# One decoder layer on one core: shared-expert tiles placed beside the routing, experts that gather rows by token and add into the result

### What is the reference?

```python
xf = layernorm(x).reshape(-1, 256)                    # 4096 rows
xn = layernorm(xf) * ln_scale + ln_bias
probs = softmax(xn @ gate_w.T)                        # 8 experts
tk_probs, tk_idx = top_k(probs, 2)
tk_probs = tk_probs / (sum(tk_probs) + 1e-5)
w = sum(tk_probs[..., None] * onehot(tk_idx), axis=1) # (4096, 8), two nonzero in a row
out = swiglu(xf, sWg, sWu, sWd)                       # the shared expert, all rows
for e in range(8):
    out = out + w[:, e:e+1] * swiglu(xf, Wg[e], Wu[e], Wd[e])
x = x + out
# swiglu(x, wg, wu, wd) = (silu(x @ wg) * (x @ wu)) @ wd, inner width 512
```

### Which lines change?

- The shared weights are loaded, split and kept from the start of the cross attention on. There, SyncE also stores every tile of `XF` to DRAM (`xf_rows`), and the last 8 tiles of `X` to `acc`.
- phase_early runs the first 24 shared tiles. The routing's VectorE chain is cut into chunks, one after each tile step. The experts' gate and up weights are loaded at its start and split one expert at a time at later steps. GpSimd scatters, by 64 indirect DMAs, only (weight, row number), 8 bytes, to each slot (`slot_rows`), and reads the list back. Each finished tile of `X` is stored to `acc`. The down weights are loaded after the routing.
- phase_experts gathers its rows from `xf_rows` by row number (indirect), scales the result with the slot's weight, and adds it into `acc` by an indirect DMA with an add; each such DMA waits for the one before to have landed.
- phase_late runs the last 8 shared tiles, adds them to `acc`'s rows, and copies the rest of `acc` to the output from DRAM to DRAM.

```diff
@@ phase_attention, GpSimd @@
-            pool.dma_start(xs.rearrange("(t p) d -> p t d", p=P), zero[:, :, :].to_broadcast([P, NTM, D])).then_inc(xs_cleared, 16)
+            for rows in (T["xf_rows"], T["acc"]):
+                pool.dma_start(rows[NT * P:, :], zero[:, 0, :]).then_inc(spare_cleared, 16)
...
@@ phase_cross, SyncE, GpSimd, ScalarE @@
+            for n, (w, raw) in enumerate(zip(("sWg", "sWu", "sWd"), T["shared_raw"])):
+                sp.dma_start(raw[:, :, :], T[w].rearrange("(k p) n -> p k n", p=P)).then_inc(shared_in, 16)
...
+            def keep(i):
+                sp.wait_ge(xf_done, i + 1)
+                sp.dma_start(T["xf_rows"][i * P:(i + 1) * P, :], XF[:, i, :]).then_inc(kept, 16)
+                if i >= EARLY_TILES:
+                    sp.dma_start(T["acc"][i * P:(i + 1) * P, :], X[:, i, :]).then_inc(kept, 16)
+            for i in range(NT + L_XF):
+                if i < NT:
+                    load(i)
+                for b in (2, 3):
+                    if i == (b - 1) * TB + 3:
+                        load_products(b)
+                if i >= L_XF:
+                    keep(i - L_XF)
...
+            for n, (high, low) in enumerate(T["shared_split"]):
+                pool.wait_ge(shared_high, n + 1)
+                pool.tensor_tensor(low[:, :, :], T["shared_raw"][n][:, :, :], high[:, :, :], ALU.subtract).then_inc(shared_low, 1)
+                pool.wait_ge(shared_low, n + 1)
...
+            act.wait_ge(shared_in, 16 * 3)
+            for n, (high, low) in enumerate(T["shared_split"]):
+                act.activation(high[:, :, :], T["shared_raw"][n][:, :, :], ACT.Copy).then_inc(shared_high, 1)
...
@@ shared_tiles replaces shared_half: the same tile work; plain loops, one bank for psY, x read in place @@
+def shared_tiles(nc, ctx, T, tag, n, base, high_base, x_of, x_ready, beside, result):
...
+    def tensor(pe):
+        for s in range(steps):
+            beside["tensor"](pe, s)
...
+            i = s - 2
+            if 0 <= i < n:
+                pe.wait_ge(ht_in, base + i + 1)
+                if i:
+                    pe.wait_ge(y_in, base + i)
+                for k in range(KF):
+                    for a, b in PRODUCTS:
+                        mm = pe.matmul(psY[:, 0, 0:D], HT[a][:, i % 2, k, :], wd[b][:, k, :], start=(k == 0 and (a, b) == PRODUCTS[0]),
+                                       stop=(k == KF - 1 and (a, b) == PRODUCTS[-1]))
+                mm.then_inc(y_done, 1)
...
@@ phase_early replaces phase_route and phase_scatter @@
+SPLIT_ORDER = [7, 6, 0, 1, 2, 3, 4, 5]
+def split_step(x):
+    return min(max(10 + 2 * SPLIT_ORDER.index(x), 4 * x + 7 if 4 * x < EARLY_TILES else 0), EARLY_TILES + 2)
...
+        def route(dve):
+            n = [0]
+            def link(ins):
+                n[0] += 1
+                ins.then_inc(step_done, 1)
+                dve.wait_ge(step_done, n[0])
+            dve.wait_ge(const, 4)
+            link(dve.tensor_reduce(top[:, :], LG[:, :, :], axis=AX.X, op=ALU.max))
+            dve.tensor_tensor(ex[:, :, :], LG[:, :, :], over_e(top[:, :]), ALU.subtract).then_inc(max_off, 1)
+            yield
...
+                if shift in (2, 8):
+                    yield
+                a, shift = 1 - a, 2 * shift
...
+            link(dve.tensor_copy(slot_i[:, :, :], slot_of[:, :, :]))
+            link(dve.tensor_scalar(slot_i[:, :, :], slot_i[:, :, :], P.bit_length() - 1, None, ALU.logical_shift_right))
+            link(dve.tensor_copy(slot_tile[:, :, :], slot_i[:, :, :]))
+            link(dve.tensor_scalar(slot_of[:, :, :], slot_of[:, :, :], float(NTM), None, ALU.mult))
+            link(dve.scalar_tensor_tensor(slot_of[:, :, :], slot_tile[:, :, :], float(1 - P * NTM), slot_of[:, :, :], ALU.mult, ALU.add))
+            dve.tensor_copy(POS[:, :, :], slot_of[:, :, :]).then_inc(slots_done, 1)
+            yield
...
+        def vector_beside(dve, s):
+            next(chain, None)
+            for x in SPLIT_ORDER:
+                if split_step(x) == s:
+                    for n, (w, high, low) in enumerate(T["split"]):
+                        dve.wait_ge(w_high, 2 * SPLIT_ORDER.index(x) + n + 1)
+                        dve.tensor_tensor(low[:, x, :, :], w[:, x, :, :], high[:, x, :, :], ALU.subtract).then_inc(w_low, 1)
+        def scalar_beside(act, s):
+            if s == 0:
+                act.wait_ge(max_off, 1)
+                act.activation(ex[:, :, :], ex[:, :, :], ACT.Exp).then_inc(exp_done, 1)
+            for x in SPLIT_ORDER:
+                if split_step(x) == s:
+                    act.wait_ge(w_in[SPLIT_ORDER.index(x) // 2], 64)
+                    if 4 * x < EARLY_TILES:
+                        act.wait_ge(kept[x], 16 * 4)
+                        act.wait_ge(t_done, 4 * x + 4)
+                    for w, high, low in T["split"]:
+                        act.activation(high[:, x, :, :], w[:, x, :, :], ACT.Copy).then_inc(w_high, 1)
+        def tensor_beside(pe, s):
+            if s == 6:
+                pe.wait_ge(const, 2)
+                pe.wait_ge(chosen_done, 1)
+                flat = both[:, :, :].rearrange("p t e -> p (t e)")
+                pe.matmul(ps[:, 0, :, :].rearrange("p t e -> p (t e)"), before[:, :], flat, start=True, stop=True)
+                pe.matmul(ps[:, 1, :, :].rearrange("p t e -> p (t e)"), ones[:, :], flat, start=True, stop=True).then_inc(counted, 1)
...
+            for x in SPLIT_ORDER:
+                for name in ("Wg", "Wu"):
+                    sp.dma_start(T[name.upper()][:, x, :, :], T[name][x, :, :].rearrange("(k p) n -> p k n", p=P)).then_inc(w_in[SPLIT_ORDER.index(x) // 2], 16)
+            for i in range(EARLY_TILES):
+                if i == EARLY_TILES - 2:
+                    sp.wait_ge(slots_in, 16)
+                    sp.wait_ge(slots_done, 2)
+                    for x in range(NE):
+                        sp.dma_start(T["WD"][:, x, :, :], T["Wd"][x, :, :].rearrange("(k p) n -> p k n", p=P)).then_inc(wd_in, 16)
+                sp.wait_ge(y_in, i + 1)
+                sp.dma_start(acc[i * P:(i + 1) * P, :], X[:, i, :]).then_inc(kept[i // 4], 16)
...
+            rows = slot_rows.rearrange("(p t) c -> p t c", p=P)
+            pool.dma_start(rows, spare[:, :, :]).then_inc(slots_in, 16)
+            pool.wait_ge(slots_in, 16)
+            pool.wait_ge(slots_done, 1)
+            for t in range(NT):
+                for c in range(TOP):
+                    pool.indirect_dma_start(out=slot_rows, out_offset=bass.IndirectOffsetOnAxis(ap=POS[:, c, t:t + 1], axis=0),
+                                            in_=own[:, c, t, :], in_offset=None).then_inc(scattered, 16)
+            pool.wait_ge(scattered, 16 * TOP * NT)
+            pool.dma_start(slots[:, :, :], rows).then_inc(slots_in, 16)
+            pool.wait_ge(slots_in, 32)
+            pool.tensor_copy(tokens[:, :], slots[:, :, 1]).then_inc(spare_set, 1)
+            pool.wait_ge(spare_set, 3 + TOP)
...
@@ phase_experts @@
+            def gather(i):
+                if i >= 2:
+                    pool.wait_ge(t_done, base + i - 1)
+                pool.indirect_dma_start(out=xt[:, i % 2, :], out_offset=None, in_=xf_rows,
+                                        in_offset=bass.IndirectOffsetOnAxis(ap=tokens[:, i:i + 1], axis=0)).then_inc(x_in[i % 2], 16)
+            def add(i):
+                pool.wait_ge(y_in, base + i + 1)
+                if i:
+                    pool.wait_ge(added, 16 * i)
+                pool.indirect_dma_start(out=acc, out_offset=bass.IndirectOffsetOnAxis(ap=tokens[:, i:i + 1], axis=0),
+                                        in_=yt[:, i % 2, :], in_offset=None, compute_op=ALU.add).then_inc(added, 16)
+            gather(0)
+            for i in range(NTM + 2):
+                if i + 1 < NTM:
+                    gather(i + 1)
+                if i >= 2:
+                    add(i - 2)
+            pool.wait_ge(added, 16 * NTM)
             for e in range(2):
-                pool.wait_ge(y_out[e], 16 * (NTM // 2))
+                pool.wait_ge(x_in[e], 16 * (NTM // 2))
...
-                        dve.wait_ge(y_out[e], at(i - e, 8, 0))
-                    dve.tensor_copy(yt[:, e, :], psY[:, e, 0:D]).then_inc(y_in, 1)
+                        dve.wait_ge(added, at(i, 16, -16))
+                    dve.tensor_scalar(yt[:, e, :], psY[:, e, 0:D], slots[:, bass.ds(i, 1), 0], None, ALU.mult).then_inc(y_in, 1)
...
-            act.wait_ge(T["experts_in"], 16 * 3 * NE)
-            for x in range(NE):
-                for w, high, low in SPLIT:
-                    act.activation(high[:, x, :, :], w[:, x, :, :], ACT.Copy).then_inc(w_high, 1)
...
@@ phase_late replaces phase_combine @@
+        def add_to_acc(dve, i, y):
+            if i == 0:
+                dve.wait_ge(acc_in, 16)
+            return dve.tensor_tensor(al[:, i, :], y, al[:, i, :], ALU.add)
...
+            rows = xf_rows[first:NT * P, :].rearrange("(t p) d -> p t d", p=P)
```

(258 more changed lines are left out.)

323 lines of the change are left out of this document (117 added, 206 removed).

### What did one profiled run look like?

One profiled execution on the slowest core, in us unless ns is written; L12 is line 12 of the kernel. 1 busy time (PEld: TensorE's weight loads), 2 busy tenths in 40 slices (PEclk: granted clock), 3 DMA queues, 4 the chain that ended last, 5 costly groups with the idle time before them and its releaser, 6 DMA issues. The chain is left out here.

```text
span 2071.5 us, 37006 instructions
## 1 busy us (share of the span) xinstructions
PE 1805.4 (87%) x11908; PEld 1180.0 (57%) x11909; DVE 1278.5 (62%) x2547; ACT 1038.5 (50%) x2238; POOL 333.6 (16%) x443
## 2 busy tenths in 40 slices
PE   7799999999999998989899999430949999999676
PEld 3343333333333333788789999320837888888565
DVE  6497999999999980523789998420452222222255
ACT  2206888878878887213578888300242332332121
POOL 3000000000000000300222222256020111101254
PEclk9856999999999999969999999665979999999898
DMA  5641211121112100431010100242511111111343
GB/s 166 173 184 25 46 28 25 28 45 27 25 31 44 26 3 30 137 111 80 6 54 5 53 4 4 112 150 86 203 56 44 51 51 48 51 51 51 129 136 113
DMA packets 91255, 139.22 MB, mean 67 GB/s; under 512 B 19165, under 2 KB 64657, under 8 KB 89617
## 3 DMA queue, kind: packets, MB, share of 16 engines
q1 hardware_dynamic: 78128, 101.75, 17.1%
q0 software_dynamic: 11920, 35.66, 5.0%
q10 hardware_dynamic: 1104, 0.43, 0.1%
HBM read 73.51 MB, written 53.81 MB: 61 GB/s over the span
## 5 line engine op out<-in xcount | busy, mean ns | idle before, releaser
L495 DVE TENSOR_REDUCE half_max<-psA 128x1 f32<-128x512 f32 x1024 | 634.4, 683 | 43.4 <-PE psA L545 43.0
L526 ACT ACTIVATE PT<-psB 128x1024 f32<-128x1024 f32 x512 | 517.9, 1026 | 171.1 <-PE psB L555 170.9
L545 PE MATMUL psA<-KS,QS 48*128 48x512 f32 x1024 | 409.8, 484 | 24.8 <-PEq L101 15.7
L555 PE MATMUL psB<-QS,KS 50*128 50x512 f32 x1024 | 366.9, 460 | 0.4 <-ACT PT L526 0.4
L574 PE MATMUL psO<-PT,VG 128*32 128x256 f32 x4096 | 332.0, 397 | 4.8 <-ACT OU L516 0.9
L545 PEld LDWEIGHTS psA<-KS,QS 48*128 48x128 f32 x1024 | 170.2, 197 | 251.3 <-DVE half_max L495 190.9
L574 PEld LDWEIGHTS psO<-PT,VG 128*32 128x32 f32 x4096 | 82.4, 108 | 192.4 <-issue 124.1
L1885 DVE TENSOR_TENSOR m_xT<-m_psT,m_xT 128x256 fp32r<-128x256 f32 x72 | 30.6, 424 | 248.6 <-ACT m_xT L1927 248.6
L1332 ACT ACTIVATE x_probs<-x_scores,x_neg_max 128x77 f32<-128x77 f32 x512 | 176.4, 358 | 3.7 <-DVE x_neg_max L1238 3.5
L555 PEld LDWEIGHTS psB<-QS,KS 50*128 50x128 f32 x1024 | 146.4, 188 | 19.8 <-ACT PT L526 17.4
L1182 PE MATMUL psYx<-VO,x_ET 128*128 (+1 forms) x640 | 146.0, 383 | 1.4 <-ACT x_ET L1355 0.9
(11 more groups left out here) (202 smaller groups left out, 2827.6 us busy)
## 6 DMA issues: line engine op xcount, KB each, us to landing
QS<-q_parts SPq DMA_DIRECT2D x96, 128.0 KB
xs<-zero_row POOLq DMA_DIRECT2D x1, 9216.0 KB, 29.8
m_x<-xs SPq DMA_DIRECT2D x72, 128.0 KB
ys<-m_y POOLq DMA_DIRECT2D x72, 128.0 KB, 2.0
q_parts<-part SPq DMA_DIRECT2D x16, 512.0 KB, 2.7
OT<-OU SPq DMA_DIRECT2D x32, 256.0 KB, 2.6
KS<-k_parts SPq DMA_DIRECT2D x32, 128.0 KB
WG<-in_Wg SPq DMA_DIRECT2D x8, 512.0 KB
```

What stands on the lines that cost most here:

```text
L495: dve.tensor_reduce(half_max[:, h * TB + t, n:n + 1], psA[:, bank_of(slot, 2 * v + r), :], axis=AX.X, op=ALU.max).then_inc(max_taken, 1)
L526: act.activation(PT[:, k % 4, 2 * a:2 * a + 2, :].rearrange("p h n -> p (h n)"), psB[:, u % 2, :, :].rearrange("p a n -> p (a n)"), ACT.Ex ...
L545: pe.matmul(psA[:, bank_of(slot, m), :], QS[top:top + KQ, slot, h // 2, t * P:(t + 1) * P], KS[top:top + KQ, slot, n * HALF:(n + 1) * HALF ...
L555: mm = pe.matmul(psB[:, u % 2, r, :], KS[top:top + KM, slot, c * P:(c + 1) * P], QS[top:top + KM, slot, a, half * HALF:(half + 1) * HALF], ...
```

### What were the times without the change?

| what | before |
|---|---|
| median of 3 runs | 2071.23 us (2064.66 to 2071.52) |
| the profiled execution's own time | 2073.11 us |
| its span | 2071.5 us |
| TensorE (PE) busy | 1805.4 us, 87% |
| VectorE (DVE) busy | 1278.5 us, 62% |
| ScalarE (ACT) busy | 1038.5 us, 50% |
| GpSimd (POOL) busy | 333.6 us, 16% |
| mean granted TensorE clock | 0.918 |
| DMA moved | 139.22 MB in 91255 packets |

### Faster or slower?

| what | before | after |
|---|---|---|
| median | 2069.03 us (4 runs, 2064.66 to 2071.52) | 1997.82 us (4 runs, 1997.14 to 2011.45) |
| span of the profiled execution | 2071.5 us | 1996.6 us |
| TensorE (PE) busy | 1805.4 us | 1794.5 us |
| GpSimd (POOL) busy | 333.6 us | 409.4 us |
| mean granted TensorE clock | 0.918 | 0.931 |

The account below looks back on a forecast made before the run. TensorE, where fed, was taken to set the pace: 1326 us to the cross attention's end, 158 early stage (1484), experts to 1870, last stage 65 (1935), plus 5 for unseen waits: 1940 us, range 1895 to 2010.

Parts of the forecast that it names:

- end of the cross attention: Start of the early stage: cross attention ends about 1320 us, plus about 6 us for splitting shared weights, giving 1326.
- early stage, to the experts' first gather: 24 shared tiles beside routing and scatter: TensorE about 158 us, GpSimd about 153, so 1326 + 158 = 1484 us.
- expert stage: 72 expert tiles at 5.2 us, 375, plus 11 of filling and block change, ending at 1870 us.
- last stage: Final 8 shared tiles at 5.1 us plus about 25 for loads, filling, draining and last store: 65 us.
- reserve: Added to the sum of the stages: 5 us for waits that the forecast could not see.
- The main cause of the gain: Removes the separate routing, wide scatter's starving, exposed split, and half the last stage's tiles with their gathers.
- two chains beside each other in the early stage: TensorE's 26 steps plus filling, splits and routing, about 158 us, beside GpSimd's slots, 64 issues and read-back, about 153.
- the rival named in the forecast: Expert stage: adding DMAs wait for each other and share the gathers' queue; 202 us more, end 2140; slower 0.08.
- The strongest way to the other side, adds too slow for the tiles: Expert stage: add and gather take 8 us a turn instead of 5.2, 202 us more, end 2140; slower 0.08.
- The split of the shared weights ahead of the cross attention: Before the cross attention: splitting the shared weights there adds about 6 us.
- The 8.0 us a tile: Last stage of the kernel before: 128 us for 16 tiles, read as paced by gathers and adds.

### Why was the prediction right in direction and near its range's upper end?

The forecast was 1940 us, within 1895 to 2010; measured were 1997.82. In the profiles the terms came out so:

| term, us | forecast | measured |
|---|---|---|
| end of the cross attention | 1326 | 1333 |
| early stage, to the experts' first gather | 158 | 216 |
| expert stage | 386 | 393 |
| last stage | 65 | 54 |
| reserve | 5 | 0 |

- **The main cause of the gain, as forecast.** Work that stood alone now stands beside shared tiles, and the last stage has no gathers and adds of its own. With 16 shared tiles early and 16 late, as before, the changed kernel took 2007.84 us (ratio 0.9693, against 0.9688 with 24 and 8). In that kernel the stretch from the last routing logit to the first expert transpose took 186.3 us instead of 229.6, because the routing, which had left TensorE idle from 1330 us to the first shared tile, and the exposed split of the experts' weights now lie beside tiles: 43 us, which no run splits between the two. The last stage took 94.6 us instead of 128.0: 33 us, with the gathers and the adds on VectorE gone (the loading back of `X` and the loops went too; no run takes these apart). Moving 8 tiles from the last stage to the early one then takes 41 us from the last (53.7) and adds 33 to the early one (219.1).
- **The step that failed: two chains beside each other in the early stage.** The stage was forecast at 158 us and took 216. The forecast took the longer of TensorE's 158 us and GpSimd's 153 us, on the reading that it was the wide 1 KB rows of the scatter that had starved TensorE. Both chains were sized well alone: slots 60 us after the stage began (65 forecast), the scatter's 64 issues in 81 us (81 forecast), and without the scatter the first expert transpose came at 1485 us, where the forecast had the stage's end at 1484. Together they nearly add: TensorE did 50 matmuls in the 70 us from 1410 to 1480 us, hardly anything in most of the time that the scatter ran. With the scatter alone left out, and with it the experts' share of the result, the kernel took 1922.28 us, 75.5 us less. The cause is the rate of GpSimd's indirect DMAs: one every 1.27 us starves ScalarE, VectorE and so TensorE, with 8-byte pieces and a DMA share of 0.04; one every 1.3 us, never more than two in flight, starves them as well (42 matmuls in 70 us); one every 2.6 us by waiting for each landing, or every 2.7 us by memsets between them, starves nothing, and 64 ordinary DMAs of the same pieces, one every 0.53 us, starve nothing (the memsets and the ordinary DMAs in one run each). The rows of before could have warned: GpSimd was the only busy thing in that stretch, and the DMA share was 0.29, less than the 0.60 at which TensorE later ran at full pace.
- **Luck in the number.** The forecast gained 131 us and the kernel 71. That 1997.82 us still lies under 2010 is owed to the width of the range: neither a term nor the rival named in the forecast priced the starving, which cost 58 us of the early stage against the sum.
- **The strongest way to the other side, adds too slow for the tiles, did not come.** The fear was that each add, waiting for the one before to land, would stretch a turn from 5.2 to 8 us. An add took GpSimd 1.59 us to issue and a gather 1.00, together 2.6 in a turn of 5.2. TensorE did 502 matmuls in 100 us, in the kernel before 499.
- **Small terms.** The split of the shared weights ahead of the cross attention put its end back by 11.4 us, forecast 6: GpSimd waited 8.96 us for ScalarE's first split, and then its three subtractions of 2.34 us stood ahead of its first step of the row statistics, which began at 1001.6 us instead of 991.5. The last stage was 11 us shorter than forecast: 8 tiles at 5.2 us leave 12 us for filling and draining, where 25 were put down. The 8.0 us a tile that the forecast read off the last stage of before, and put down to gathers and adds alone, holds its filling and draining; from 1960 to 2060 us it did 435 matmuls, 6.9 us a tile.

One rule could have been taken for the cause. The Trainium skill, in "SBUF — State Buffer", section "SBUF: two separate sides", has VectorE and GpSimd share a port pair that one locks for a whole instruction, and says that TensorE, ScalarE and VectorE's own pair "never wait on anyone". That lock doesn't explain this: ScalarE, which has no part in it, idled 37.6 us with its input written, and GpSimd held nobody up when it was 84% busy with memsets and spread indirect DMAs, or 99% with ordinary DMAs. Loading of code doesn't show up as the cause either: between 1420 and 1485 us, where ScalarE and VectorE idled longest, the trace has no packet of an instruction queue, and the kernel before, whose shared tiles run in loops, starved as well. It isn't ruled out, as not every engine's loads need be in the trace. What inside the chip is short at this rate was not found: the trace shows neither a DMA backlog (the list's last DMA had landed 1.4 us after GpSimd began to wait for it) nor the semaphore that was late.

The runs don't show the rate at which it begins, only that it lies between one indirect DMA every 2.6 us and one every 1.3. Whether gathers do it as scatters do was not tried alone. In the last stage of before, gathers went out in bursts of four to eight, one every 1.25 us, and ScalarE had unexplained waits of up to 4.1 us; so part of the 33 us that this stage lost may be the same effect.

### What carries over to other kernels?

Don't count GpSimd's indirect DMAs as work beside the other engines when they go out back to back; here 64 of them took 81 us and cost 75.5. At half the rate they cost the other engines nothing, but they last twice as long: spread out and started no earlier they made this kernel 2019.47 us, as the experts then waited for the list. So start them early enough to be spread, and judge a "free" side chain by what the other engines did beside it in the trace before, not by how many bytes it moves. Adding rows into the result by indirect DMA, one per tile, was free under a stage that TensorE bounds, and it took the gathers and the adds out of the stage that follows.

### What did the runs show of the hardware that was not expected?

- An indirect DMA of 128 pieces took GpSimd 0.96 us to issue, whether a piece was 1 KB or 8 bytes; an ordinary one of the same 8-byte pieces 0.54 us; one that adds 1.59 us.
- Indirect DMAs every 1.27 us left ScalarE and VectorE idle for up to 37.6 and 31.5 us at a time with their inputs ready; at every 2.6 us, beside the same work, TensorE ran 5.2 us a tile as if they weren't there.
- During that starving the granted clock of TensorE fell to a mean of 0.57 of full speed over 1410 to 1480 us, so near its lower level, 1.2 GHz; before it, with TensorE 9.77 us busy in 10, it was 1.00.
